# Value products of both key tiles at one place in the attention loop

### What is the reference?

```python
def attention(x_q, x_k, x_v, mask):
    q, k, v = heads(x_q @ Wq.T + bq), heads(x_k @ Wk.T + bk), heads(x_v @ Wv.T + bv)
    scores = einsum('bhqw,bhkw->bhqk', q, k) / sqrt(W) - 10000.0 * (1.0 - mask)
    return einsum('bhqk,bhkw->bhqw', softmax(scores), v)

x = x + tanh(g_xattn) * attention(layernorm(x), ctx, ctx, mask)
x = x + tanh(g_ffn) * ffn(layernorm(x))   # argmax block mask, relu, two products
```

### What was edited?

The two value products of a unit, which stood one behind the third score (q = 2) and one behind the seventh (q = 6) of the next unit, both stand behind the third. Nothing else differs; the last unit's values are issued as before.

```diff
@@ def tensor(pe), loop over the units of attention
                 elif u < SPREAD:
                     for n in todo[len(todo) * q // SCORES:len(todo) * (q + 1) // SCORES]:
                         slot(n)
-                if q % HG == VALUES_AT and u > 0:
-                    values(u - 1, q // HG)
+                if q == VALUES_AT and u > 0:
+
+                    values(u - 1, 0)
+                    values(u - 1, 1)
 
             if u % 2 and u > 1:
                 denominators(u // 2 - 1)
```

### What does the profiler show before the change?

How to read it: one execution, slowest core, us unless ns; L and a number is a source line. 1 busy time by engine, 2 the same in 40 slices (tenths; PEclk the granted TensorE clock), 3 DMA queues, 4 the chain that set the end, 5 groups by cost and what they waited for, 6 DMA issues and landing times.

```text
span 435.9 us, 6029 instructions; the slowest of 8 cores (431.4 to 435.9 us)
## 1 busy us (share of the span) xinstructions
PE 406.0 (93%) x2150; PEld 149.3 (34%) x2150; DVE 350.0 (80%) x682; ACT 211.7 (49%) x369; POOL 246.0 (56%) x127
## 2 busy tenths in 40 slices
PE   1989999999989999999999999999838999999996
PEld 0444343343332222222222222222323545555553
DVE  2567898899889889888888887767479879889872
ACT  4365333744258667766676767899700101101110
POOL 1074386999757989989899798986902001000000
PEclk9999999999999999999999999999968999999999
DMA  7979999989977600600023000460000000000000
GB/s 212 309 180 259 236 147 302 332 252 314 323 245 175 207 2 1 194 0 2 1 77 118 2 0 2 97 195 0 25 0 2 2 0 24 2 0 26 0 26 24
DMA packets 25422, 46.98 MB, mean 108 GB/s; under 512 B 4256, under 2 KB 14128, under 8 KB 25136
## 3 DMA queue, kind: packets, MB, share of 16 engines
q1 hardware_dynamic: 20784, 29.81, 26.0%
q0 software_dynamic: 4608, 16.78, 12.1%
HBM read 29.11 MB, written 9.44 MB: 88 GB/s over the span
## 4 chain that ended last, share of the span: by engine, by line
PE 68%; DVE 11%; SPq 8%; DMA 6%; ACT 4%; issue 2%; POOL 1%; ACTq 0%; DVEq 0%
PE banks L1049 13%; PE banks L1036 13%; PE banks L145 8%; PE banks L1012 8%; SPq L324 8%; PE banks L146 7%; PE banks L147 7%; DMA arena<-in_w 4%; PE banks L1055 3%; DVE banks L519 2%; DVE maxima L935 2%; PE banks L646 2%; PE banks L1425 2%; PE banks L628 2%; DMA arena<-in_ctxT 2%
## 5 line engine op out<-in xcount | busy, mean ns | idle before, releaser
L903 ACT ACTIVATE arena<-banks 128x512 f32<-128x512 f32 x256 | 134.6, 601 | 45.5 <-PE banks L1036 44.1
L935 DVE TENSOR_REDUCE maxima<-banks 128x1 f32<-128x512 f32 x144 | 93.4, 686 | 18.3 <-PE banks L1012 17.3
L1036 PE MATMUL banks<-Q_stack,K_stack 98*128 98x512 f16 x256 | 84.3, 382 | 1.8 <-DMA Q_stack<-shift 1.6
L519 DVE CUSTOM_DVE_ANT_0 banks<-banks,arena 128x512 f32<-128x512 f32 x112 | 74.0, 724 | 5.9 <-PE banks L677 5.8
L1049 PE MATMUL banks<-arena,V 128*32 128x512 f32 x512 | 69.0, 604 | 0.6 <-ACT arena L889 0.6
L854 POOL TENSOR_TENSOR arena<-arena 128x1536 f32<-128x1536 f32 (+1 forms) x16 | 50.8, 3177 | 18.5 <-ACT arena L903 18.5
L1012 PE MATMUL banks<-K_stack,Q_stack 97*128 97x512 f16 x144 | 55.1, 383 | 1.6 <-DVE maxima L935 0.6
L953 DVE TENSOR_TENSOR banks<-banks,arena 128x512 f32<-128x512 f32 (+1 forms) x59 | 48.3, 818 | 9.9 <-ACT arena L903 9.6
L1036 PEld LDWEIGHTS banks<-Q_stack,K_stack 98*128 98x128 f16 x256 | 22.6, 97 | 90.2 <-ACT arena L903 71.3
L859 POOL TENSOR_TENSOR arena<-arena 128x1536 f32<-128x1536 f32 (+1 forms) x16 | 50.9, 3181 | 2.3
L864 POOL TENSOR_TENSOR arena<-arena 128x1536 f32<-128x1536 f32 (+1 forms) x15 | 48.5, 3235 | 2.2
(11 more groups left out here) (137 smaller groups left out, 544.3 us busy)
## 6 DMA issues: line engine op xcount, KB each, us to landing
arena<-in_w POOLq DMA_DIRECT2D x16, 512.0 KB, 10.4
w_spilled<-arena POOLq DMA_DIRECT2D x16, 512.0 KB, 8.6
K_stack<-w_spilled SPq DMA_DIRECT2D x6, 1024.0 KB, 9.1
arena<-in_ctxT SPq DMA_DIRECT2D x8, 512.0 KB, 7.3
K_stack<-arena SPq DMA_DIRECT2D x32, 128.0 KB, 7.0
K_stack<-V SPq DMA_DIRECT2D x16, 128.0 KB, 6.9
arena<-w_spilled SPq DMA_DIRECT2D x2, 1024.0 KB, 13.7
arena<-in_WkT SPq DMA_DIRECT2D x2, 512.0 KB, 5.6
```

The source lines that it names most:

```text
L519: dve.tensor_tensor_reduce(out=bank, in0=bank, in1=mask_b[:, c * N:(c + 1) * N], scale=1.0, scalar=LOWEST, op0=ALU.add, op1=ALU.max, accum ...
L903: act.activation(probs[u % 2, jj][:, h, :], banks[:, score_bank(SCORES * u + q), :], ACT.Exp).then_inc(exp_done, 1)
L935: dve.tensor_reduce(maxima[:, g, column:column + 1], bank, AX_X, ALU.max).then_inc(slot_free, 1)
L1036: pe.matmul(banks[:, score_bank(n), :], K[0:ROWS, h, j // ST, g, j % ST * P:(j % ST + 1) * P], Q[0:ROWS, g, h, :], start=True, stop=True). ...
```

### How fast was the old version?

| what | value |
|---|---|
| profiled execution | 437.68 us |
| span of its slowest core | 435.9 us |
| PE busy | 406.0 us (93%) |
| DVE busy | 350.0 us (80%) |
| ACT busy | 211.7 us (49%) |
| POOL busy | 246.0 us (56%) |
| exponentials, L903 | x256, 134.6 us busy, first at 128.8, last at 308.0 us |
| slot reductions, L935 | x144, 93.4 us busy, 18.3 us idle before them |
| value products, L1049 | x512, 69.0 us busy, first at 133.4, last at 311.1 us |
| granted TensorE clock, 134 to 311 us | 1.00 |

### Faster or slower?

New time over old: 1.0228, so slower.

The kernel became slower: 451.93 us (median of 4 runs, 449.46 to 452.26) against 441.3 us for the kernel before on the same chip (439.83 to 441.84); ratio 1.0228, 95% interval 1.0204 to 1.0252, about 10 us (10.6 us between the medians). The forecast was 446 us, 436 to 451 us.

A forecast was written before the change was run, and what follows sets the result against it. The prediction took TensorE to set the pace in attention, with VectorE idling behind the pair. It counted +5 us for the units with slots and +1 us or less for the last 8, and predicted 446 us, range 436 to 451 us.

The forecast's parts named there:

- The direction: Whole kernel: slower, 446 us predicted; chance of slower 0.60, of within half a per cent 0.20, of faster 0.20.
- the first mechanism: Units with slots: the pair holds TensorE about 1.9 us, VectorE has 2.0 us in hand and idles for 0.9 us.
- The cut from 7 to 5 us: Units with slots: some of the 0.9 us may replace VectorE waits already there, so +5 us is counted, not +7 us.
- The saved seam: TensorE, two float32 products in a row: about 0.14 us less at the seam and 0.10 us less before it, per unit.
- the term for the last 8 units: Units without slots: ScalarE starves about 0.5 us behind the pair, 4.7 us a unit against 4.5 us, +1 us or less.
- the term for the slots: The 23 units with slots: 6.3 to 6.4 us each against 6.0 us, +7 us, counted as +5 us.

### Why was the prediction wrong?

**The main cause of the measured 10 us.** VectorE has two kinds of work in attention: it reduces the slots, the extra score products that TensorE puts among the scores of the first 23 units, and in each unit it makes two adds of exponentials. The change moves the second value product away from VectorE's second add. Before, each product held TensorE for 1.00 us while VectorE had reductions and one add of 0.69 us to make. Now one hole of 1.86 us in TensorE's supply of slots has a single add, VectorE idles 0.94 us behind it, and the second add stands among the slots, where TensorE waits for their banks. This costs 5.7 us in the 23 units with slots, from the first exponential to the last slot (143.8 us for 138.1 us). When VectorE's reductions were cut from 0.68 to 0.29 us, the pair cost -0.6 us there. When only the second add was moved behind the pair, that stretch took 137.8 us; when only the first add was moved from behind the second to behind the third slot, 156.2 us. Behind that, to the last value product (the last stretch), the same hole starves ScalarE (0.70 to 0.95 us in each unit) and costs 3.3 us; with exponentials of half the columns it costs -0.5 us. On four of the cores a lower granted clock adds 1.6 us.

**The direction and the first mechanism held.** It was forecast that a seam is saved, that TensorE waits all the same, and that VectorE idles for 0.9 us behind the pair; the trace has 0.94 us. From that came +7 us for the 23 units with slots, cut to +5 us because some idle time might only replace old; 5.7 us was measured. A unit took 143.8 / 23 = 6.25 us, for 6.00 us before. Some of the idle time did replace old: 22 pairs times 0.94 us is 20.7 us, but VectorE's waits for slots grew by 8.7 us (26.0 us for 17.3), as its wait behind the denominators, in every second unit, fell from 1.05 to 0.44 us and short waits behind the single products went. The cut from 7 to 5 us had no sum behind it, and that it came so near is in part luck. The saved seam is there as well: 16 records in 1.86 us, where two separate products take 2.00 us.

**The step that failed is the term for the last 8 units.** It was put at +1 us or less, from a starvation of ScalarE of 0.5 us in a unit and 4.7 us for a unit against 4.5; those two figures alone make 8 x 0.2 = 1.6 us, so the sum was off as well. The trace has 0.95 and 0.70 us and 9.71 / 2 = 4.86 us for a unit, against 8.96 / 2 = 4.48 us before: 8 x 0.38 = 3.0 us of the 3.3 us. Part of the starving is old here too: before, ScalarE waited 0.79 us once in two units, now 0.95 + 0.70 = 1.65 us. The error is what ScalarE has in hand when the pair begins. With the four banks full it would be four exponentials, about 2.0 us; when the pair began at 303.31 the exponentials in hand ended at 300.87 + 4.03 = 304.90, which is 1.59 us or three of them, and at the pair of 298.59 it was 1.33 us, against a hole of 1.85 us and 0.42 us from a score to its exponential.

**A cost that was not foreseen is the clock.** On four of the eight cores, the slowest one among them, the last stretch took 49.5 us and not 47.9 us. Windows of core 4 around the start of the last group of heads (busy us of each engine, then the granted TensorE clock, DMA share, GB/s):

```profile
278.00:288.00 10.00, 8.87 (x51) 2.15 (x43) 5.42 (x9) 7.64 (x16) 9.68 (x4) 1.00 0.46 107
288.00:292.00 4.00, 3.86 (x18) 1.00 (x19) 1.84 (x3) 1.47 (x3) 2.01 (x1) 0.57 0.03 1
292.00:302.00 10.00, 9.62 (x59) 2.40 (x57) 4.93 (x4) 8.29 (x17) 6.96 (x3) 1.00 0.68 210
```

The mean of 0.57 is a clock of 0.50, which is 1.2 GHz, in most of these 4 us, and the pair took 3.28 us, from 288.14 to 291.42, instead of 1.86 us. Ahead of it TensorE had only eight scores in 2.94 us, the later ones at ScalarE's pace, and then stood idle for 0.68 us until ScalarE had copied the attention output of the group before out of its bank. In the kernel before four scores in 1.04 us and 0.62 us of idle time stood there, and the clock was 1.00 on all eight cores. The drop goes with the pair: it came on 12 of the 32 cores of the four profiled kernels that have the pair behind the third score and whole exponentials, and on none of the 40 cores of the five kernels with the products apart, the one with two scores between them included. What decides between the cores is open, as all eight had the same eight scores and the same 0.68 us ahead of the pair; that the thin stretch brings the drop is argued, not shown.

**What the range missed.** The parts of attention add up: 5.7 + 3.3 = 9.0 us, and up to 10.6 us on the cores with the drop; about 10 us was measured. With the last stretch sized right, the forecast would have been 5 + 3 = 8 us, 449 us; the rest is the clock, which stood in no term, and the 0.7 us by which the term for the slots was short. The two profiled executions lie 14.6 us apart (437.68 and 452.26 us). Of that, 3.9 us is in the projections (by the medians of the cores, 130.0 and 126.1 us), where no instruction differs: their windows had a granted clock of 1.00 in the one and down to 0.81 in the other. It is not the pair's doing: in the profiled runs of this pair with reductions of a quarter of the columns and with exponentials of half of them, on another chip, the first exponential came at 126.7 and 126.6 us, as before the change (126.1 us). The profiled execution of before also lies under all four that made its median (439.83 to 441.84 us), whose clocks are not on record. If they had the lower clock in the projections too, the 10 us is all the change's, which fits the sum of the parts; that they did is not shown. The Trainium skill, "TensorE: Matmul & The Clock Gate", Part 1, describes a peak-current limit of 13/16 of the full clock (81%) once three cores of a die run dense matmuls. The level agrees: core 0 had 0.81 in each microsecond from 80 to 90 us. The condition alone does not decide it here: the same products on all eight cores ran at 1.00 in the profiled execution of before.

**What the forecast took for the limit.** It said that TensorE sets the pace in the units with slots. That was true only in part: with reductions of a quarter of the columns and the products apart, the stretch with slots fell from 138.1 to 131.3 us. TensorE and VectorE bounded it together, so an order that makes either of them wait soon costs time. The Trainium skill, "Perfetto Trace Analysis", section Optimization Strategy, says that a gap that repeats on the engine that should be saturated can mean too few buffers; here TensorE's wait for a slot's bank (0.38 us ahead of the slot at 170.90 us) came back eleven times on core 7 between 130 and 262 us, 4.4 us in all, against twice and 0.6 us before the change, which fits. But with both adds behind the pair, and no bank more, it came once, 0.3 us.

### What carries over to other kernels?

Where one engine's fixed order has long pieces that feed nobody, list what each consumer has in hand when such a piece begins (banks filled, other work due there) and set its other work against it. Moving the long piece without moving that work lost 10 us here; the same pair with both adds behind it was 0.9% slower than the kernel before, and the products apart with both adds together lost 2.9%. Do this for each stage by itself: the waits that cost time were VectorE's in the units with slots and ScalarE's in those without.

### What was not expected of the hardware?

Float32 products save little when they stand together: two in a row take 1.86 us and one alone 1.00 us, so the seam is worth 0.14 us, 4 us over 31 units. It did not show in the time as long as the consumers of the scores and slots were the limit. Where the consumer had less to do (exponentials of half the columns, in the units without slots; reductions of a quarter of them, in the units with slots) the pair gained 0.5 and 0.6 us, much less than that sum.

The granted clock showed three values: 1.00; 0.50 for some microseconds at the start of the last group of heads on four cores; and 0.81, between the levels of 1.2 and 2.4 GHz, in stretches of the projections in one execution. There the first exponential came some 4 us later (130.0 us for 126.1 us) with no instruction changed.
